# Output projection three pairs behind and ahead of the norms; q's two parts moved on ScalarE and VectorE

**Profile.** The page is one execution under the profiler, slowest core; times in us unless marked ns, Lnnn a source line. Parts: engine busy times, 40 slices in busy tenths (PEclk is TensorE's granted clock), DMA queues, the critical chain, the costliest instruction groups (busy, mean ns, idle before and its releaser), DMA issues.

```text
span 1016.0 us, 38504 instructions
## 1 busy us (share of the span) xinstructions
PE 928.2 (91%) x15063; PEld 597.4 (59%) x15063; DVE 813.6 (80%) x1949; ACT 716.3 (71%) x1348; POOL 631.4 (62%) x668
## 2 busy tenths in 40 slices
PE   4689999999999989999999999999999999999995
PEld 1356656566665656566565665656666566656663
DVE  6777978788887877888788897888888887887772
ACT  5567777777777767767767776777777776776771
POOL 7465756666666655757666575666666665675663
PEclk9899999999999999999999999999999999999997
DMA  4133353533434343553534435354353644334452
GB/s 137 21 63 75 63 107 64 100 65 75 95 64 104 65 95 64 72 100 62 107 66 79 89 67 103 64 98 69 73 93 68 105 65 98 62 72 90 62 90 46
DMA packets 288820, 80.20 MB, mean 79 GB/s; under 512 B 262016, under 2 KB 288256, under 8 KB 288640
## 3 DMA queue, kind: packets, MB, share of 16 engines
q1 hardware_dynamic: 288640, 77.73, 41.4%
HBM read 11.08 MB, written 4.19 MB: 15 GB/s over the span
## 4 chain that ended last, share of the span: by engine, by line
PE 73%; SPq 8%; issue 6%; DMA 5%; ACT 3%; DVE 3%; POOL 2%; ACTq 0%; POOLq 0%; DVEq 0%
PE b_o L693 9%; PE b_s L667 9%; PE b_n L636 7%; PE b_o L652 7%; PE b_s L584 5%; PE b_s L586 5%; PE b_s L585 4%; DMA oT_lo<-o_lo 4%; PE b_y L584 4%; PE b_o L686 3%; PE b_y L586 2%; PE b_y L585 2%; SPq L383 2%; SPq L386 2%; SPq L369 2%
## 5 line engine op out<-in xcount | busy, mean ns | idle before, releaser
L457 POOL TENSOR_TENSOR w_lo<-weights,w_hi 128x512 f16<-128x512 f32 x256 | 291.5, 1160 | 23.2 <-ACT w_hi L951 19.8
L450 POOL TENSOR_TENSOR norm_inv<-norm_prod,minus_half 128x1 f32<-128x1 f32 x128 | 69.5, 543 | 323.7 <-DVE norm_prod L1195 319.5
L1166 DVE SCALAR_TENSOR_TENSOR weights<-b_s,causal 128x512 f32<-128x512 f32 x256 | 164.8, 686 | 48.6 <-PE b_s L667 48.5
L938 ACT ACTIVATE k_hi<-b_k,norm_inv 128x512 f16<-128x512 f32 x127 | 87.3, 687 | 132.4 <-POOL norm_inv L450 132.4
L951 ACT ACTIVATE w_hi<-weights 128x512 f16<-128x512 f32 x256 | 153.5, 625 | 24.9 <-PE b_o L693 22.4
L463 POOL TENSOR_TENSOR o_lo<-o,o_hi 128x512 f16<-128x512 f32 x127 | 147.6, 1162 | 1.3 <-ACT o_hi L964 1.3
L693 PE MATMUL b_o<-v_hi,w_hi 128*128 128x66 f16 x1024 | 113.9, 195 | 0.0
L693 PE MATMUL b_o<-v_lo,w_hi 128*128 128x66 f16 x1024 | 112.8, 194 | 0.0
L693 PE MATMUL b_o<-v_hi,w_lo 128*128 128x66 f16 x1024 | 112.1, 193 | 0.0
L636 PE MATMUL b_n<-q_sq,head_sum 128*32 128x256 f32 x512 | 81.1, 389 | 30.8 <-ACT k_sq L925 26.2
L1183 DVE TENSOR_REDUCE b_n<-b_n 128x1 f32<-128x256 f32 x128 | 54.9, 429 | 67.4 <-PE b_n L636 66.6
(11 more groups left out here) (255 smaller groups left out, 2976.5 us busy)
## 6 DMA issues: line engine op xcount, KB each, us to landing
x_in<-X SPq DMA_DIRECT2D x16, 256.0 KB, 4.0
x_res<-X SPq DMA_DIRECT2D x16, 256.0 KB, 3.3
out<-out_sb SPq DMA_DIRECT2D x16, 256.0 KB, 2.6
k_tok<-k_hi SPq DMA_TRANSPOSE x128, 2.3
k_tok<-k_lo SPq DMA_TRANSPOSE x128, 2.4
oT_hi<-o_hi SPq DMA_TRANSPOSE x127, 3.2
oT_lo<-o_lo SPq DMA_TRANSPOSE x127, 2.4
wv<-WvT SPq DMA_DIRECT2D x1, 512.0 KB, 3.8
```

Of the source, the lines that this page charges most:

```text
L457: pool.tensor_tensor(w_lo[:, h], weights[:, h], w_hi[:, h], ALU.subtract).then_inc(w_lo_ready[h], 1)
L1166: dve.scalar_tensor_tensor(out=weights[:, h], in0=b_s_both[:, h].rearrange("p (c q) -> p c q", c=C), scalar=W_SCALE, in1=causal_all, op0=A ...
```

**Old kernel.**

- time, median of 3 runs (range): 1017.33 us (1015.24 to 1018.87)
- the profiled execution: 1017.83 us, span 1016.0 us
- TensorE matmul busy: 928.2 us, 91%
- VectorE busy: 813.6 us, 80%
- ScalarE busy: 716.3 us, 71%
- GpSimd busy: 631.4 us, 62%
- mean granted TensorE clock: 0.986

**Reference program.**

```
xn = layernorm(x)
q, k, v = heads(xn @ Wq.T), heads(xn @ Wk.T), heads(xn @ Wv.T)
qn, kn = max over tokens of |q|, of |k|            # one number for each head
q, k = q / qn, k / kn
num = cumsum(v) + einsum('nd,nde->ne', q, cumsum(k[:, None] * v[None, :]))
den = arange(1, n + 1) + einsum('nd,nd->n', q, cumsum(k))
s = merge_heads(num / den) @ Wo.T + bo
g = silu(ffn(xn))                                  # silu(gate) * up, then down
out = x + s * g
```

**Modification.** Six things move. The output projection takes the pair of three steps ago, not of two, and stands ahead of the norms instead of behind the states; its turned operands get a third buffer. ScalarE makes q's hi part between the squares of q and k instead of after both. VectorE makes q's lo part ahead of the norms' maxima (and of the FFN's product) instead of behind them. Since a batch's projection ends a step later, the mixing of the batch before goes from step 2 to step 3, and its residual, store and next residual load from step 3 to step 4. The prefix sums of the next batch's rows go from step 3 to step 2, with their copy and split from step 4 to step 3. At the end of the program one more projection is left over for after the loop.

```diff
@@ -179,8 +179,8 @@
         o = sb("o", [P, 2, C, 2, DH])
         o_hi = sb("o_hi", [P, 2, C, 2, DH], F16)
         o_lo = sb("o_lo", [P, 2, C, 2, DH], F16)
-        oT_hi = sb("oT_hi", [P, 2, C, P], F16)
-        oT_lo = sb("oT_lo", [P, 2, C, P], F16)
+        oT_hi = sb("oT_hi", [P, 3, C, P], F16)
+        oT_lo = sb("oT_lo", [P, 3, C, P], F16)
 
         b_s_both = ctx.enter_context(nc.psum_tensor("b_s", [P, 2, 512], F32))
         b_q = pb("b_q")
...
@@ -363,18 +363,18 @@
                 sp.dma_start(k_tok[:, n % 2, 1], k_lo[:, n % 2, 0:3 * P], transpose=True).then_inc(k_tok_in[n % 2], 16)
 
             def turn_outputs_hi(u):
-                if some(u - 1):
-                    sp.wait_ge(y_part, u - 1)
+                if some(u - 2):
+                    sp.wait_ge(y_part, u - 2)
                 sp.wait_ge(o_hi_ready, u + 1)
-                sp.dma_start(oT_hi[:, u % 2], o_hi[:, u % 2].rearrange("p c h e -> p (c h e)"), transpose=True)\
-                    .then_inc(oT_hi_in[u % 2], 16)
+                sp.dma_start(oT_hi[:, u % 3], o_hi[:, u % 2].rearrange("p c h e -> p (c h e)"), transpose=True)\
+                    .then_inc(oT_hi_in[u % 3], 16)
 
             def turn_outputs_lo(u):
-                if some(u - 1):
-                    sp.wait_ge(y_part, u - 1)
+                if some(u - 2):
+                    sp.wait_ge(y_part, u - 2)
                 sp.wait_ge(o_lo_ready, u + 1)
-                sp.dma_start(oT_lo[:, u % 2], o_lo[:, u % 2].rearrange("p c h e -> p (c h e)"), transpose=True)\
-                    .then_inc(oT_lo_in[u % 2], 16)
+                sp.dma_start(oT_lo[:, u % 3], o_lo[:, u % 2].rearrange("p c h e -> p (c h e)"), transpose=True)\
+                    .then_inc(oT_lo_in[u % 3], 16)
 
             def turn_rows(b):
                 if some(b - 1):
@@ -409,10 +409,10 @@
                     if not (first and t == 0):
                         turn_outputs_hi(u - 1)
                         turn_outputs_lo(u - 1)
+                    if t == 4 and not first:
+                        store(b - 1)
+                        load_residual(b)
                     if t == 3:
-                        if not first:
-                            store(b - 1)
-                            load_residual(b)
                         if b + 2 < NB:
                             sp.wait_ge(xn_ready, b + 2)
                             load_x(b + 2)
@@ -458,8 +458,8 @@
 
             def outputs_lo(u):
                 pool.wait_ge(o_hi_ready, u + 1)
-                if some(u - 1):
-                    pool.wait_ge(oT_lo_in[u % 2], 16 * (u // 2))
+                if u >= 2:
+                    pool.wait_ge(oT_lo_in[(u - 2) % 3], 16 * ((u - 2) // 3 + 1))
                 pool.tensor_tensor(o_lo[:, u % 2], o[:, u % 2], o_hi[:, u % 2], ALU.subtract)\
                     .then_inc(o_lo_ready, 1)
 
@@ -701,11 +701,11 @@
                     pe.wait_ge(oT_hi_last, 1)
                     pe.wait_ge(oT_lo_last, 1)
                 else:
-                    pe.wait_ge(oT_hi_in[u % 2], 16 * (u // 2 + 1))
-                    pe.wait_ge(oT_lo_in[u % 2], 16 * (u // 2 + 1))
+                    pe.wait_ge(oT_hi_in[u % 3], 16 * (u // 3 + 1))
+                    pe.wait_ge(oT_lo_in[u % 3], 16 * (u // 3 + 1))
                 if t == 0 and some(mixed_before):
                     pe.wait_ge(mixed_ready, mixed_before)
-                split_product(b_y[:, :], [w[:, t, :] for w in wo_p], (oT_hi[:, u % 2], oT_lo[:, u % 2]),
+                split_product(b_y[:, :], [w[:, t, :] for w in wo_p], (oT_hi[:, u % 3], oT_lo[:, u % 3]),
                               start=(t == 0), stop=(t == NP - 1)).then_inc(y_part, 1)
 
             def ffn_gate(b, f):
@@ -852,10 +852,16 @@
                     if t == 7:
                         ffn_down(b)
 
-                    if t == 3 and not first:
+                    if first and t == 3:
+                        pe.wait_ge(wo_hi_ready, 1)
+                        pe.wait_ge(wo_lo_ready, 1)
+                    if not (first and t < 3):
+                        project_out(u - 3)
+
+                    if t == 3 and not last:
+                        pe.wait_ge(xc_lo_ready, b + 2)
+                    if t == 4 and not first:
                         pe.wait_ge(out_ready, b)
-                    if t == 4 and not last:
-                        pe.wait_ge(xc_lo_ready, b + 2)
                     if t in (5, 7) and not last:
                         pe.wait_ge(vs_lo_ready, 2 * b + (t + 1) // 2)
                     if more:
@@ -864,11 +870,6 @@
                         pe.wait_ge(o_ready, u)
                     states(u, half, pair, NP * b + (4 if t < 4 else 8))
 
-                    if first and t == 2:
-                        pe.wait_ge(wo_hi_ready, 1)
-                        pe.wait_ge(wo_lo_ready, 1)
-                    if not (first and t < 2):
-                        project_out(u - 2)
                     if more:
                         spread_norms(n)
 
@@ -890,15 +891,16 @@
                     attend_own(u, 0, half, pair)
                     if more:
                         pe.wait_ge(norm_sq_ready, n + 1)
-                    if t == 2 and not first:
+                    if t == 2 and not last:
+                        sum_xn(b + 1)
+                    if t == 3 and not first:
                         turn_mixed(b - 1)
-                    if t == 3 and not last:
-                        sum_xn(b + 1)
                     if t in (4, 6) and not last:
                         sum_values(b + 1, t // 2 - 2)
                     attend_own(u, 1, half, pair)
 
             batches(body)
+            project_out(PAIRS - 3)
             project_out(PAIRS - 2)
             pe.wait_ge(o_ready, PAIRS)
             for c in range(C):
@@ -958,8 +960,8 @@
 
             def copy_outputs(u):
                 act.wait_ge(o_ready, u + 1)
-                if some(u - 1):
-                    act.wait_ge(oT_hi_in[u % 2], 16 * (u // 2))
+                if u >= 2:
+                    act.wait_ge(oT_hi_in[(u - 2) % 3], 16 * ((u - 2) // 3 + 1))
                     act.wait_ge(o_lo_ready, u - 1)
                 act.activation(o_hi[:, u % 2], o[:, u % 2], ACT.Copy).then_inc(o_hi_ready, 1)
 
@@ -1068,11 +1070,10 @@
                         act.activation(wo_sq[:, :, :], wo_s[:, :, :], ACT.Square).then_inc(wo_sq_ready, 1)
                     if more:
                         square_q(n)
+                        scale_q(n)
                         square_k(n)
                     if first and t == 0:
                         copy_sums(0, 1)
-                    if more:
-                        scale_q(n)
                     if t in (1, 3, 5):
                         silu_hidden(b, t // 2)
                     if t == 7:
@@ -1098,8 +1099,8 @@
 
             batches(body)
             act.wait_ge(oT_ps_last, 1)
-            act.wait_ge(y_part, PAIRS - 2)
-            act.activation(oT_hi[:, (PAIRS - 1) % 2], b_q[:, :].rearrange("p (c q) -> p c q", c=C), ACT.Copy)\
+            act.wait_ge(y_part, PAIRS - 3)
+            act.activation(oT_hi[:, (PAIRS - 1) % 3], b_q[:, :].rearrange("p (c q) -> p c q", c=C), ACT.Copy)\
                 .then_inc(oT_hi_last, 1)
 
         @block.vector
@@ -1390,10 +1391,12 @@
                     more = n < PAIRS
                     if not (first and t == 0):
                         normalise(u - 1)
+                    if t == 3 and not last:
+                        split_xc(b + 1)
                     if t == 3 and not first:
+                        mix(b - 1)
+                    if t == 4 and not first:
                         add_residual(b - 1)
-                    if t == 4 and not last:
-                        split_xc(b + 1)
                     if t in (5, 7) and not last:
                         split_sums(b + 1, t // 2 - 2)
                     if t < 4:
@@ -1410,13 +1413,12 @@
                         ln_moments(b + 1)
                     if t == 1 and not last:
                         ln_apply(b + 1)
-                    if t == 2 and not first:
-                        mix(b - 1)
+                    if more:
+                        split_q(n)
                     if t in (2, 4, 6):
                         multiply_up(b, t // 2 - 1)
                     if more:
                         reduce_norms(n)
-                        split_q(n)
                     if first and t == 0:
                         split_sums(0, 1)
                     split_state(u)
@@ -1437,8 +1439,8 @@
             batches(body)
             normalise(PAIRS - 1)
             dve.wait_ge(oT_hi_last, 1)
-            dve.tensor_tensor(oT_lo[:, (PAIRS - 1) % 2], b_q[:, :].rearrange("p (c q) -> p c q", c=C),
-                              oT_hi[:, (PAIRS - 1) % 2], ALU.subtract).then_inc(oT_lo_last, 1)
+            dve.tensor_tensor(oT_lo[:, (PAIRS - 1) % 3], b_q[:, :].rearrange("p (c q) -> p c q", c=C),
```

(5 more changed lines are left out.)

**Forecast.** TensorE, busy 91% of the span and working in program order, was taken to bound the kernel, so its idle waits count. The sum was 1017 - 20 + 11 - 3 = 1005 us, with 991 to 1020 us in range.

**After the run.** New time over old: 0.9883, so faster.

The changed kernel takes 1005.26 us, median of 4 runs (1004.28 to 1006.61), against 1017.42 us for the kernel before on the same chip: a ratio of 0.9883, 95% interval 0.9862 to 0.9905, or 12.2 us less. The profiled execution has a span of 1002.6 us, 13.4 less than before. TensorE is busy 936.4 us of it, which is 8.2 us more than before, and idle 66.2 us, which is 21.6 less.

A forecast was written before the change was run, and what follows sets the result against it.

The forecast's parts named there:

- the wait for the turned outputs: TensorE ahead of the output projection: nearly all of the wait in the batches goes, 16 to 22 us, 20 in the sum.
- a new wait ahead of the spread: TensorE behind the states, for VectorE's maxima: 0.05 to 0.2 us a pair, 6 to 20 us, 11 in the sum.
- the wait for the squares of k: TensorE ahead of the norms, 26.2 us: changes form, the earlier projection hides only some 3 us.
- q's new order: ScalarE: q's hi part (0.68 us) before the square of k delays it 0.4 to 0.6 us, so little is won.
- The strongest other way: Spread exposed in every pair costs 0.3 us with waking TensorE, 38 us against some 22 won: 1032 us; slower's chance 0.15.

**Why the prediction held, and which of its terms did not.**

The time was forecast as 1005 us and measured as 1005.26. That it came so close is luck. The sum took 20 us off for the wait for the turned outputs, put 11 us on for a new wait ahead of the spread and took 3 us off for the wait for the squares of k. Each of the three has the right sign and was too small, by 13, 25 and 13 us, and the errors cancel.

**The cause of the result.** The projection at a distance of three pairs wins 32.6 us: with that distance and its third buffer, the projection and q's parts in their old places, the kernel takes 985.5 us against 1018.1. The smaller moves that go with it (prefix sums, store and residual, without the mixing) gave nothing by themselves, 1020.5 us against 1017.2. The other two parts of the change give back most of the gain. Moving the projection ahead of the norms brings that to 991.1 us, and making q's parts earlier brings it to 1005.3.

**The wait for the turned outputs goes: right, the size too small.** This is TensorE's wait, ahead of the output projection, for the DMA that turns the outputs' low part. The forecast took 20 us for it, from a range of 16 to 22, leaving out of the 24.5 us of TensorE's wait for that DMA what lies outside the batches. Measured were 32.6 us. Nearly all of the idle time ahead of the projection went (28.8 us to 3.7, and what is left stands at the end of the program), and none of it turned into waiting elsewhere: TensorE's wait ahead of the norms, for ScalarE's squares of k, is 25.7 us with the distance alone, 26.2 before. The part that was missed is what a long wait costs afterwards: TensorE's busy time fell by 8.5 us for the same matmuls. In the kernel before, a wait of 2.29 us was followed by some 3 us at half clock (0.50 granted, 1.2 GHz), in which the scores took 1.40 us instead of 0.78, about 1.4 us lost in that step. The stretches around four such falls, at 62, 372, 854 and 994 us, hold 5.9 of the 8.5 us. With the distance alone, and in the changed kernel, the clock fell nowhere between 55 and 960 us. Where the other 2.6 us come from was not isolated. That a wait for a DMA can send TensorE back to its lower clock is also what the Trainium skill says (TensorE: Matmul & The Clock Gate, "HAM oscillation — how this bites in real kernels"); the trace agrees with 0.50 granted behind that wait.

**The spread loses its cover: right, but the price was 36 us and not 11.** The spread is the product that hands the norms' maxima to all partitions. In the changed kernel its operand comes just behind the states: norms, then VectorE's 0.45 and 0.17 us, then the spread. Idle time ahead of it rose from 3.6 us to 22.7, and this 19.1 us is inside the forecast's 6 to 20 us. What was not in the sum is TensorE's busy time, 16.7 us higher with the projection ahead of the norms than with it behind the states. On the chain of work that ended last, the spread took 0.12 us behind the projection, since its weights (0.41 us of load) went in while the projection's last matmul ran; behind a wait it takes 0.39. In its new place the projection wins back some 0.1 us of this in each pair. The Trainium skill states that weight loads are pulled ahead of running matmuls while the matmuls stay in program order (TensorE: Matmul & The Clock Gate, "Step-by-step: what each phase is for"); the trace agrees for the spread before. In the changed kernel the load goes in only with its late matmul: in this program the wait for the operand stands ahead of both, and TensorE's weight loads waited 37.3 us for it, 4.3 us before.

**The earlier place hides the wait for the squares of k: right, the size too small.** The forecast expected little, some 3 us, since q's hi part now delays that square. Measured were 16 us: idle time ahead of the norms is 30.3 us with the distance alone and 14.1 with the whole change. With q's parts put back in their old order it is 3.1, so the place by itself hides 27 us and q's new order gives 11 of them back.

**q's new order is a loss, and was named only as a reason why little would be won.** Put back, it takes 14.2 us off the changed kernel: 11.0 us less idle time ahead of the norms, 4.7 ahead of the spread. With the projection behind the states nothing stands in front of the norms to hide it, and the same order costs 46.8 us (1032.4 us against 985.5). The chain shows q's hi part on ScalarE, 0.58 us, directly ahead of the square of k that TensorE waits for. The lo part on VectorE moved in the same runs, and the two were not tried apart.

**Could the place pay without the distance?** Not together with q's new order: at a distance of two pairs that takes 1114.6 us, and TensorE waits 114.0 us for the turned low part. The low outputs are made behind the norms' inverse, turned by a DMA of 2.55 us and projected ahead of the next norms, which give the next inverse. Once round this loop took 7.94 us, and a step took 8.33 us on average, against 7.59 in the kernel before. With q's old order it was not run; none of q's parts stands in the loop that the chain shows.

Put together, 1018.1 - 32.6 + 35.8 - 16.2 gives 1005.1 us, where 35.8 is the 19.1 us of idle time and the 16.7 us of busy time. The strongest other way that the forecast named was 0.3 us in each pair for the exposed spread, 38 us in all, and 1032 us for the kernel. Its price was nearly right, though half of it is busy time and not waiting: 35.8 us in 126 pairs is 0.28 us. The kernel did not become slower because the distance won 33 us where that way had 22, and because the earlier place hid another 16.

**What to carry to other kernels.**

A change of several parts that lands where the sum said may still hold a part that should go: here the distance alone, 985.5 us, beats the whole by 20 us, and only runs with one part at a time show it. When a long product is moved ahead to hide one wait, look for the wait that it was hiding in its old place, and count the weight load that can no longer be done early. For a consumer that was late once in a batch, one more buffer and one more step of distance paid here; moving it earlier at the same distance can close a loop through the engines that feed it.

**What the runs showed of the hardware that was not expected.**

A wait of 2.29 us of TensorE was followed by a granted clock of 0.50 for about 3 us. The other falls between 55 and 1000 us stand behind waits of 2.1, 1.8 and 2.0 us, and none is seen behind that kernel's other waits in this stretch, the longest 1.7 us. But the length of a wait alone does not decide it. The kernel before with only the prefix sums, store and residual moved shows no fall behind a wait of 2.4 us at 370 us, and one behind a wait of 1.6 us at 430 us (us, TensorE busy (instructions), granted clock, DMA share, GB/s):

```profile
370.00:375.00 5.00, 4.82 (x89) 1.00 0.67 77
...
430.00:435.00 5.00, 4.61 (x77) 0.66 0.34 69
```

A product of only four columns costs 0.12 us on the chain when its weights load under the matmul ahead, and 0.39 us when it has to wait for its operand.
